# A two-layer WKV and mixture-of-experts kernel: three buffers of k, deferred squares of the ternary weights, routing in one go behind the last logits, expert 0 loaded in the first stage

## Chip, cores, metric

One Trainium2 chip, the kernel runs on one of its cores. Times are device microseconds of one execution. Before the change the median of three runs is 680.5 us (678.88 to 680.7).

## The reference

x has 4 x 512 tokens of 512 channels. Layer 0 mixes along time with a bidirectional decayed sum, and then applies a mixture of experts in which each token goes to one of 8 experts, scaled by its score, besides a shared expert. Layer 1 mixes again with the same second input f, and applies two ternary linear layers with 8-bit activations.

```python
tf = sigmoid(sum(time_emb));  decay = exp(-exp(w)) * (0.5 + 0.5 * tf)
ek = exp(min(k, 30));  ekv = ek * v                     # k = v = f
nf, df = forward scans of ekv, ek;  nb, db = the reverse scans
num = nf + nb - ekv + exp(min(u + k, 30)) * v;  den = df + db - ek + exp(min(u + k, 30))
y = sigmoid(r) * num / max(den, 1e-8) * (0.8 + 0.2 * tf)          # r = x
# layer 0
e = argmax(y @ router_w);  s = sigmoid(max(y @ router_w))
x1 = x + expert_e(y * s) + shared(y)            # each: (silu(a @ gate) * (a @ up)) @ down
# layer 1: y of x1, then bitlinear(gelu(bitlinear(y, w1)), w2), where
rms = rsqrt(max(mean(w * w), 1e-5));  w_quant = clip(round(w * rms), -1, 1) / rms
```

The mean of the squares of w1 and w2 is what the kernel calls the squares.

## The kernel before, in words

Channels lie on the partitions and time along the free axis: 16 chunks of 128 channels x 512 steps per layer (NCH = 16; chunk n of layer 0, chunk 16 + n of layer 1). One chunk passes through three computing engines and two queues. GpSimd clamps k (`guards`, L521), multiplies the sources by it (`sources`, L535), prepares the bonus (`bonus`, L543, in place in k's buffer), adds it to the numerator (`numerator`, L549) and applies the gate (`gated`, L554). ScalarE does the exponentials and `source`, and the tanh of the gate (`gates`, L671). VectorE does the four scans (`scans`, L1123), the reciprocal (`invert`) and the `quotient` (L1153). SyncE's queue loads k (`k_load`, L385), x (`x_load`), one pair of weight tiles per chunk for the squares (L407 to L410) and the shared expert's three matrices (L411). k has two buffers, so the load of k of chunk n waits until the numerator of chunk n - 2 is done.

The program has three stages. The first is a loop of 21 steps z (STEPS_A). Step z scans chunk z (z < 16), steps 18 to 20 scan chunks 16 to 18; from z = 4 on it also does column tile k = z - 4 of the shared expert on TensorE (L973 to L1004). After every fourth one TensorE computes four `down` products (L937), and the next block of tokens begins with its router logits. When the last block's logits are there (k = 12), VectorE turns them into routing: `route_1` (one-hot), then two cumulative products on TensorE (L1005 to L1010, behind the up product), then `route_2` (positions of the 2048 tokens in slot order, and tables). With the positions, GpSimd sends 16 tiles of tokens to their slots with indirect DMAs (`scatter`, L584, in step z = 17), in the same program order as its work on chunks 17 and later. When these have landed, ScalarE's queue loads the first tiles of slots (`xe_load`, L712).

The second stage goes over 23 tiles of slots s: gate, up, transpose and down product of the expert of that tile (`e_gate`, `e_up`, `e_h`, `e_down`, L1031 to L1057), each 8 matmuls of 512 columns, while chunks 19 to 31 of layer 1 run beside it, one for each s, and while ScalarE makes weights ternary: two units for each s below 8. In it GpSimd issues the loads of k itself (L560), the loads of the units and the indirect loads of x. The SyncE queue loads the experts' matrices (`matrix`, L422) in two halves of one buffer; the half of experts 1, 3, 5, 7 is that of the shared expert before. Expert 0 is loaded when SyncE's queue has left its loop of 20 loads of k (L401). The third stage is the ternary feed-forward network of layer 1, 16 tiles of tokens.

All order is written out by hand: each engine's program is one fixed sequence with semaphore waits.

## Time and profile before

| | |
|---|---|
| median of three runs | 680.5 us |
| the profiled execution | 681.54 us, its span 679.8 us |
| busy, share of the span | TensorE 573.5 us (84%), VectorE 487.1 (72%), ScalarE 343.4 (51%), GpSimd 317.5 (47%) |
| chain that ended last | TensorE 61%, issue 15%, GpSimd 10%, VectorE 8%, ScalarE 3%, DMA 2% |
| mean granted TensorE clock | 0.98 |

In the page's 40 slices of 17 us each TensorE is idle in the first three (0 to 57 us), busy for nearly all of the next ten, dips between 210 and 265 us, where routing and scatter lie, and is nearly full from 320 to 545 us. In the timelines below SPq and POOLq are the instructions by which an engine's queue issues DMAs; the bracket at the end of a line is the idle time of that engine before it and what ended it.

### The profile page before, as it was taken

What the parts mean: (1) busy time and instruction counts of PE and PEld (TensorE: products, weight loads), DVE (VectorE), ACT (ScalarE), POOL (GpSimd) and SP (SyncE); (2) the same over time, 40 slices, a digit from 0 to 9 for tenths busy, and PEclk for the clock granted to TensorE, in tenths of its full rate; (3) what the DMA queues carried; (4) which work ended last, traced back from release to release, by engine and by line L of the source; (5) the groups of instructions that cost most, each with busy time, mean ns of one, the idle gap of its engine ahead of it and who ended that gap; (6) DMA issues with size and microseconds to landing.
All of it is one profiled execution on the core that took longest, in us unless ns stands there. A gap on an engine that the chain in (4) does not pass through costs nothing.

```text
span 679.8 us, 7157 instructions
## 1 busy us (share of the span) xinstructions
PE 573.5 (84%) x1827; PEld 267.4 (39%) x1838; DVE 487.1 (72%) x619; ACT 343.4 (51%) x563; POOL 317.5 (47%) x313
## 2 busy tenths in 40 slices
PE   0004989989989976988999799999999967999996
PEld 0002434434434432444444345454444422444442
DVE  5887996998993839887887898911111148999973
ACT  5325445545533143455555533336563158988871
POOL 5537564464551666465676475621001844242200
PEclk9999989999999997998999999999999979999999
DMA  3554325336330437556548738697521974566655
GB/s 113 195 175 154 125 93 161 119 109 223 133 108 0 156 140 289 215 145 216 171 124 263 238 111 270 212 273 249 174 85 35 151 139 77 103 142 129 136 128 140
DMA packets 77846, 105.67 MB, mean 155 GB/s; under 512 B 45552, under 2 KB 45680, under 8 KB 74352
## 3 DMA queue, kind: packets, MB, share of 16 engines
q1 hardware_dynamic: 61632, 68.77, 33.1%
q0 software_dynamic: 9408, 24.12, 14.9%
q10 hardware_dynamic: 6768, 12.32, 5.4%
q8 instruction: 18, 0.29, 0.2%
q14 instruction: 20, 0.16, 0.1%
HBM read 72.43 MB, written 22.54 MB: 140 GB/s over the span
## 4 chain that ended last, share of the span: by engine, by line
PE 61%; issue 15%; POOL 10%; DVE 8%; ACT 3%; DMA 2%; POOLq 0%; ACTq 0%; DVEq 0%; SPq 0%
PE bank L1021 21%; PE bank L1055 11%; PE bank L1099 7%; PE bank L1090 7%; PE bank L944 6%; PE bank L917 4%; POOL slot_rows L586 2%; POOL both L552 2%; PE bank L996 2%; PE bank L985 2%; DVE fwd L1132 1%; DVE fwd L1135 1%; POOL src L541 1%; POOL kT L547 1%; POOL ex L533 1%
## 5 line engine op out<-in xcount | busy, mean ns | idle before, releaser
L1021 PE MATMUL bank<-wexp,work 128*128 x368 | 169.7, 606 | 7.1 <-DMA wexp<-in_expert_w_dram 5.3
L1151 DVE RECIPROCAL both<-both 128x512 f32<-128x512 f32 x32 | 107.1, 3346 | 0.3
L1021 PEld LDWEIGHTS bank<-wexp,work 128*128 128x128 f32 x368 | 69.6, 194 | 88.1 <-issue 88.1
L1177 DVE SCALAR_TENSOR_TENSOR work<-work,bank 128x512 f32<-128x512 f32 x39 | 26.6, 683 | 90.5 <-ACT work L687 90.0
L1055 PE MATMUL bank<-wexp,work 128*128 x184 | 84.9, 605 | 5.7 <-issue 4.2
L541 POOL TENSOR_TENSOR src<-src,kT 128x512 f32<-128x512 f32 x32 | 40.9, 1279 | 95.4 <-ACT src L669 86.9
L660 ACT ACTIVATE ex<-ex 128x512 f32<-128x512 f32 x32 | 20.1, 629 | 99.9 <-POOL ex L532 99.4
L1090 PE MATMUL bank<-region,wexp 128*128 128x512 bf16 x250 | 60.3, 390 | 6.0 <-ACT wexp L861 4.2
L944 PE MATMUL bank<-wexp,region 128*128 128x512 f32 x128 | 58.0, 610 | 7.0 <-DVE region L1194 7.0
L1099 PE MATMUL bank<-region,wexp 128*128 128x512 bf16 x251 | 58.0, 383 | 2.4 <-DMA wexp<-wexp 2.2
L985 PE MATMUL bank<-region,wexp 128*128 128x512 f32 x128 | 58.6, 601 | 0.0
L996 PE MATMUL bank<-region,wexp 128*128 128x512 f32 x128 | 57.6, 592 | 0.0
L687 ACT ACTIVATE work<-bank 128x512 f32<-128x512 f32 x39 | 23.1, 592 | 65.6 <-PE bank L1021 35.9
L1055 PEld LDWEIGHTS bank<-wexp,work 128*128 128x128 f32 x184 | 35.1, 193 | 52.0 <-issue 52.0
L955 PE MATMUL bank<-region,rw 128*32 128x512 f32 x32 | 5.1, 718 | 59.5 <-DVE region L1170 59.5
L734 ACT ACTIVATE work<-bank 128x512 f32<-128x512 f32 x23 | 13.7, 596 | 71.8 <-PE bank L1055 71.8
L861 ACT ACTIVATE wexp<-bank,rsc 128x512 f32<-128x512 f32 x64 | 43.1, 681 | 11.5 <-PE bank L1090 11.4
L552 POOL TENSOR_TENSOR both<-both,kT 128x512 f32<-128x512 f32 x32 | 43.3, 1354 | 9.2 <-DVE both L1141 9.2
L532 POOL TENSOR_SCALAR ex<-kT 128x512 f32<-128x512 f32 x32 | 20.3, 633 | 55.9 <-DMA kT<-in_ft_dram 55.0
L1307 DVE TENSOR_REDUCE sc<-wexp 128x1 f32<-128x1024 f32 x32 | 38.8, 1211 | 4.5 <-ACT wexp L861 4.5
L867 ACT ACTIVATE wexp<-wexp,magic,sc 128x1024 f32<-128x1024 f32 x32 | 39.4, 1233 | 5.1 <-DVE sc L1316 5.0
L547 POOL TENSOR_TENSOR kT<-ex,kT 128x512 f32<-128x512 f32 x32 | 41.1, 1286 | 0.6
(153 smaller groups left out, 969.8 us busy)
## 6 DMA issues: line engine op xcount, KB each, us to landing
wexp<-in_expert_w_dram SPq DMA_DIRECT2D x24, 1024.0 KB, 7.1
slot_rows<-work SPq DMA_DIRECT2D x24, 256.0 KB, 3.3
work<-slot_rows ACTq DMA_DIRECT2D x23, 256.0 KB, 3.0
slot_out<-work ACTq DMA_DIRECT2D x23, 256.0 KB, 4.1
kT<-in_ft_dram SPq DMA_DIRECT2D x20, 256.0 KB, 4.2
tx<-in_xt_dram SPq DMA_DIRECT2D x16, 256.0 KB, 4.3
work<-in_w1t_dram SPq DMA_DIRECT2D x16, 256.0 KB, 2.8
work<-in_w2t_dram SPq DMA_DIRECT2D x16, 256.0 KB, 3.0
```

What stands on the lines that cost most here:

```text
L541: g.tensor_tensor(out=src[:, 1], in0=src[:, 0], in1=kT[:, p], op=ALU.mult).then_inc(s_pre, 1)
L547: g.tensor_tensor(out=kT[:, p], in0=ex[:, p, 1], in1=kT[:, p], op=ALU.mult).then_inc(s_euv, 1)
L552: g.tensor_tensor(out=h_num, in0=h_num, in1=kT[:, n % 2], op=ALU.add).then_inc(s_num, 1)
L861: a_(gel[:, t % 2, j * 512:(j + 1) * 512], HPS[j][:, :], ACT.Gelu, scale=rsc1[:, t:t + 1]).then_inc(s_gelu, 1)
L944: last = mm(down_bank(m)[:, :], shT[:, m // 4 % 2, j, m % 4 * P:(m % 4 + 1) * P], wsh[:, 2, j, :], start=j == 0, stop=j == KF - 1)
L985: last = mm(GPS[k % 2][:, :], wsh[:, 0, j, c * P:(c + 1) * P], yb[:, j, :], start=j == 0, stop=j == KC - 1)
L996: last = mm(UPS[k % 2][:, :], wsh[:, 1, j, c * P:(c + 1) * P], yb[:, j, :], start=j == 0, stop=j == KC - 1)
L1021: last = mm(ps[:, :], xeT[:, s % 2, k, :], wexp[:, bass.ds(at + (m_ * KC + k) * F, F)], start=k == 0, stop=k == KC - 1)
L1055: last = mm(DPS[:, :], heT[:, j, :], wexp[:, bass.ds(at + (2 * KC + j) * F, F)], start=j == 0, stop=j == KF - 1)
L1090: last = mm(HPS[j][:, :], q1T[:, t % 2, k, :], w1T[:, k, j * 512:(j + 1) * 512], start=k == 0, stop=k == KC - 1)
L1099: last = mm(OPS[t % 2][:, :], q2T[:, t % 2, g, :], w2T[:, g, :], start=g == 0, stop=g == KG - 1)
L1151: v_.reciprocal(h_den, h_den).then_inc(s_rec, 1)
```

## The change

- k has three buffers (`kT[:, n % 3]`), so a load waits for the numerator of chunk n - 3. SyncE issues chunk n + 1's load in its iteration n, up to chunk 18 (KSP = 19); from chunk 19 on GpSimd issues them.
- The weight tiles for the squares have two pairs of buffers; the squares of pairs 0 to 4 are computed in steps 2, 3 (two) and 4 (two) instead of one pair per step, the others as before. The shared expert's matrices are loaded in iterations 0 to 2.
- At k = 12 TensorE does only three down products ahead of the last logits; the fourth comes between the logits and their transposition, which now comes ahead of the gate product. The cumulative products follow the gate product. On VectorE the logits and `route_1` come ahead of that step's `gate_t`, and `route_2` right behind it and ahead of `hidden`. On ScalarE one down copy moves behind the copy of the logits.
- The three matrices of expert 0 are loaded in iterations 7 to 9 of SyncE's first loop.

The diff, cut (the new semaphores and repeated index changes are left out):

```diff
@@ -60,6 +60,7 @@
+    KSP = NCH + 3
@@ -82,6 +83,10 @@
+    def squares_in(z):
+
+        return [[], [], [0], [1, 2], [3, 4]][z] if z < 5 else [z]
@@ -121,7 +126,7 @@
-        kT = sb("kT", [P, 2, T])
+        kT = sb("kT", [P, 3, T])
@@ -136,7 +141,7 @@
-        wstat_in = work[:, 4:6, :]
+        wstat_in = [work[:, 4:6, :], work[:, 6:8, :]]
@@ -383,41 +388,20 @@
         @block.sync
         def _(sp):
             def k_load(n):
-                if n >= 2:
-                    sp.wait_ge(s_num, n - 1)
-                sp.dma_start(kT[:, n % 2], f_v[n % NCH]).then_inc(s_k[n % 2], 16)
+                if n >= 3:
+                    sp.wait_ge(s_num, n - 2)
+                sp.dma_start(kT[:, n % 3], f_v[n % NCH]).then_inc(s_k[n % 3], 16)
             def x_load(n):
                 if n >= 2:
                     sp.wait_ge(s_gm, n - 1)
                 sp.dma_start(tx[:, n % 2], xt_v[n]).then_inc(s_x[n % 2], 16)
-            sp.dma_start(par[:, :, :], pvec).then_inc(s_par, 16)
-            k_load(0)
-            k_load(1)
-            x_load(0)
-            x_load(1)
-            sp.dma_start(rw[:, :, :], router).then_inc(s_rw, 16)
-            for n in range(NCH + 4):
-                if n >= 2:
-                    k_load(n)
-                if 2 <= n < NCH:
-                    x_load(n)
-                if n < NCH:
-                    for j, w in enumerate((w_rows(NT + n), w_rows(n))):
-                        if n >= 1:
-                            sp.wait_ge(s_stat, 2 * (n - 1) + j + 1)
-                        sp.dma_start(wstat_in[:, j], w).then_inc(s_ws[j], 16)
-                if 1 <= n <= 3:
-                    sp.dma_start(wsh[:, n - 1], shared_w[n - 1]).then_inc(s_wsh, 16)
-                if n == 4:
-                    sp.wait_ge(s_const, N_CONST)
-                if 4 <= n < NCH:
-                    for s in range(2 * (n - 4), 2 * (n - 4) + 2):
-                        sp.dma_start(rows_v[s], zero).then_inc(s_zero, 16)
-                if NCH - 4 <= n < NCH:
-                    for s in range(NT + 2 * (n - NCH + 4), min(NT + 2 * (n - NCH + 4) + 2, NS)):
-                        sp.dma_start(moe_v[s], zero).then_inc(s_zero, 16)
+            def w_load(n):
+                for j, w in enumerate((w_rows(NT + n), w_rows(n))):
+                    if n >= 2:
+                        sp.wait_ge(s_stat, 2 * (n - 2) + j + 1)
+                    sp.dma_start(wstat_in[n % 2][:, j], w).then_inc(s_ws[n % 2][j], 16)
             def matrix(e, m):
@@ -426,11 +410,40 @@
                 dst = wexp[:, (e % 2) * WE:(e % 2 + 1) * WE].rearrange("p (m k f) -> p m k f", m=3, k=KC)
                 sp.dma_start(dst[:, m], expert_w[e, m]).then_inc(s_wl[m], 16)
+            sp.dma_start(par[:, :, :], pvec).then_inc(s_par, 16)
+            k_load(0)
+            x_load(0)
+            k_load(1)
...
+                if 2 <= n:
+                    x_load(n)
+                for i in squares_in(n):
+                    w_load(i)
+                if n < 3:
+                    sp.dma_start(wsh[:, n], shared_w[n]).then_inc(s_wsh, 16)
+                if n == 4:
+                    sp.wait_ge(s_const, N_CONST)
+                if 4 <= n:
+                    for s in range(2 * (n - 4), 2 * (n - 4) + 2):
+                        sp.dma_start(rows_v[s], zero).then_inc(s_zero, 16)
+                if 7 <= n < 10:
+                    matrix(0, n - 7)
+                if NCH - 4 <= n:
+                    for s in range(NT + 2 * (n - NCH + 4), min(NT + 2 * (n - NCH + 4) + 2, NS)):
+                        sp.dma_start(moe_v[s], zero).then_inc(s_zero, 16)
+            for n in range(NCH + 1, KSP):
+                k_load(n)
+
             def rounds_of(e, row, first):
                 return sp.value_load(tabi[0:1, row, e:e + 1], min_val=first + 1, max_val=first + NS)
@@ -521,35 +534,34 @@
-                if n < NCH + 4:
-                    pool.wait_ge(s_k[p], 16 * (n // 2 + 1))
+                if n < KSP:
+                    pool.wait_ge(s_k[n % 3], 16 * (n // 3 + 1))
-                    pool.wait_ge(s_kp[p], 16 * ((n - NCH - 4) // 2 + 1))
+                    pool.wait_ge(s_kp[n % 3], 16 * ((n - KSP) // 3 + 1))
-                g.tensor_scalar(ex[:, p, 0], kT[:, p], 30.0, -FAR, ALU.min, ALU.max).then_inc(s_grd, 1)
-                g.tensor_scalar(ex[:, p, 1], kT[:, p], u30[:, l, c:c + 1], -FAR, ALU.min, ALU.max).then_inc(s_grd, 1)
+                g.tensor_scalar(ex[:, p, 0], kT[:, n % 3], 30.0, -FAR, ALU.min, ALU.max).then_inc(s_grd, 1)
+                g.tensor_scalar(ex[:, p, 1], kT[:, n % 3], u30[:, l, c:c + 1], -FAR, ALU.min, ALU.max).then_inc(s_grd, 1)
-                p = n % 2
-                g.tensor_tensor(out=src[:, 1], in0=src[:, 0], in1=kT[:, p], op=ALU.mult).then_inc(s_pre, 1)
+                g.tensor_tensor(out=src[:, 1], in0=src[:, 0], in1=kT[:, n % 3], op=ALU.mult).then_inc(s_pre, 1)
-                g.tensor_tensor(out=kT[:, p], in0=ex[:, p, 1], in1=kT[:, p], op=ALU.mult).then_inc(s_euv, 1)
+                g.tensor_tensor(out=kT[:, n % 3], in0=ex[:, p, 1], in1=kT[:, n % 3], op=ALU.mult).then_inc(s_euv, 1)
-                g.tensor_tensor(out=h_num, in0=h_num, in1=kT[:, n % 2], op=ALU.add).then_inc(s_num, 1)
+                g.tensor_tensor(out=h_num, in0=h_num, in1=kT[:, n % 3], op=ALU.add).then_inc(s_num, 1)
...
@@ -558,8 +570,8 @@
-                pool.wait_ge(s_num, n - 1)
-                g.dma_start(kT[:, n % 2], f_v[n % NCH]).then_inc(s_kp[n % 2], 16)
+                pool.wait_ge(s_num, n - 2)
+                g.dma_start(kT[:, n % 3], f_v[n % NCH]).then_inc(s_kp[n % 3], 16)
@@ -601,8 +613,8 @@
-                    if n + 2 >= NCH + 4:
-                        k_load(n + 2)
+                    if n + 3 >= KSP:
+                        k_load(n + 3)
@@ -620,8 +632,8 @@
                         guards(n + 1)
                         sources(n + 1)
                     numerator(n)
-                    if n + 2 < 2 * NCH:
-                        k_load(n + 2)
+                    if n + 3 < 2 * NCH:
+                        k_load(n + 3)
                     if n + 1 < 2 * NCH:
                         bonus(n + 1)
                 if s < NCH - 2:
@@ -676,9 +688,10 @@
                 a_(tx[:, p], tx[:, p], ACT.Identity, scale=osh[:, b:b + 1], bias=osh[:, b:b + 1]).then_inc(s_tx, 1)
             def squares(n):
+                a = n % 2
                 for j in range(2):
-                    act.wait_ge(s_ws[j], 16 * (n + 1))
-                    a_(wstat_in[:, j], wstat_in[:, j], ACT.Square, accum_out=wstat[:, j, n:n + 1]).then_inc(s_stat, 1)
+                    act.wait_ge(s_ws[a][j], 16 * (n // 2 + 1))
+                    a_(wstat_in[a][:, j], wstat_in[a][:, j], ACT.Square, accum_out=wstat[:, j, n:n + 1]).then_inc(s_stat, 1)
             def gate_tanh(k):
                 act.wait_ge(s_g, k + 1)
@@ -795,14 +808,16 @@
                     source(nxt)
                 if 3 <= k < NT - 1 and c == 3:
                     down_copy(done)
-                if 4 <= k < NT and c == 0:
+                if 4 <= k < NT - 4 and c == 0:
                     down_copy(k - 1)
-                if z < NCH:
-                    squares(z)
+                for i in squares_in(z) if z < NCH else ():
+                    squares(i)
                 if 3 <= k < NT - 1 and c == 3:
                     down_copy(done + 1)
                 if 0 <= k < NT and c == 0:
                     logit_copy(k // 4)
+                    if k == NT - 4:
+                        down_copy(k - 1)
                     gate_tanh(k)
                 if z + 1 < NCH:
                     gates(z + 1)
@@ -979,6 +994,9 @@
                     pe.wait_ge(s_wsh, 48)
                 if c == 0:
                     logits(b)
+                if k == NT - 4:
+                    down(k - 1)
+                    logit_rows(b)
                 if k >= 2:
                     pe.wait_ge(s_gt, k - 1)
                 for j in range(KC):
@@ -986,8 +1004,14 @@
                               start=j == 0, stop=j == KC - 1)
                     if j == KC - 1:
                         last.then_inc(s_g, 1)
-                if c == 0:
+                if c == 0 and b < B - 1:
                     logit_rows(b)
+                if k == NT - 4:
+                    pe.wait_ge(s_wsum, 1)
+                    mm(MPS[:, 384:386], ones[:], wsum[:], start=True, stop=True)
+                    pe.wait_ge(s_oh, 1)
+                    mm(MPS[:, 128:256], upper, rt[:, 5, :], start=True, stop=True)
+                    mm(MPS[:, 256:384], ones[:], rt[:, 5, :], start=True, stop=True).then_inc(s_cum, 1)
                 tiles = ytok_tiles(k)
                 y_tr(tiles[0:1])
                 if k >= 2:
@@ -1000,14 +1024,8 @@
                 y_tr(tiles[1:2])
                 y_tr(tiles[2:])
                 if c == 3 and b < B - 1:
-                    for m in range(4 * b, 4 * b + 4):
+                    for m in range(4 * b, 4 * b + (4 if b < B - 2 else 3)):
                         down(m)
-                if k == NCH - FIRST:
-                    pe.wait_ge(s_wsum, 1)
-                    mm(MPS[:, 384:386], ones[:], wsum[:], start=True, stop=True)
-                    pe.wait_ge(s_oh, 1)
-                    mm(MPS[:, 128:256], upper, rt[:, 5, :], start=True, stop=True)
-                    mm(MPS[:, 256:384], ones[:], rt[:, 5, :], start=True, stop=True).then_inc(s_cum, 1)
             down(NT - 4)
             pe.wait_ge(s_sq, 1)
             e_in(0)
@@ -1231,11 +1249,13 @@
                 ks = gated_in(z)
                 if n is not None:
                     scans(n)
+                if k == NT - 4:
+                    logits(k // 4)
+                    route_in()
                 if ks:
                     gate_t(ks[0])
                 if k == NT - 4:
-                    logits(k // 4)
-                    route_in()
+                    route_2(dve, st, v_)
                 if n is not None:
                     invert(n)
                 if ks:
@@ -1249,8 +1269,6 @@
                     hidden(ks[1])
                 if n is not None and z >= NCH:
                     quotient(n)
-                if z == NCH:
-                    route_2(dve, st, v_)
                 if z == NCH + 1:
                     dve.wait_ge(s_cum, 1)
                     v_.tensor_scalar(wq[:, :, 0:1], MPS[:, 384:386].rearrange("p (j o) -> p j o", o=1),
```

## Rows read from the trace of the kernel before

**Rows 1.** Busy time by stretch: us, busy per engine, granted clock, DMA share, GB/s.

```profile
57.00:110.00 53.00, 47.37 (x126) 21.32 (x127) 50.00 (x48) 25.54 (x50) 28.92 (x27) 0.97 0.42 140
398.00:546.00 148.00, 146.35 (x434) 71.48 (x433) 52.27 (x54) 60.62 (x100) 56.16 (x52) 1.00 0.62 176
```

**Rows 2.** List of waits, whole span: us in total, times, longest.

```profile
POOL ex L532 <- DMA kT<-in_ft_dram: 55.0, 20, 6.2
```

**Rows 3.** Timeline of the first stage: start us, us, engine line op.

```profile
18.10 0.33 SPq L388 DMA_DIRECT2D kT<-in_ft_dram  x1
...
19.37 1.26 POOL L547 TENSOR_TENSOR kT<-ex,kT 128x512 f32<-128x512 f32 x1
...
19.52 1.66 DVE L1170 SCALAR_TENSOR_TENSOR region<-both 128x512 f32<-128x512 f32 x1 [0.41 <-POOL both L558]
...
21.10 1.21 DVE L1132 TENSOR_TENSOR_SCAN fwd<-bank,src 128x512 f32<-128x512 f32 x1
...
25.21 0.61 POOL L532 TENSOR_SCALAR ex<-kT 128x512 f32<-128x512 f32 x1 [4.58 <-DMA kT<-in_ft_dram]
...
30.58 0.33 SPq L388 DMA_DIRECT2D kT<-in_ft_dram  x1
```

**Rows 4.** Timeline, a step of the scans that waits for nothing, on VectorE.

```profile
95.52 1.22 DVE L1132 TENSOR_TENSOR_SCAN fwd<-bank,src 128x512 f32<-128x512 f32 x1
...
104.71 0.69 DVE L1170 SCALAR_TENSOR_TENSOR region<-both 128x512 f32<-128x512 f32 x1
105.32 1.22 DVE L1132 TENSOR_TENSOR_SCAN fwd<-bank,src 128x512 f32<-128x512 f32 x1
```

**Rows 5.** Timeline of TensorE, shared experts: first logits, one block's down products.

```profile
59.51 1.94 PE L955 MATMUL bank<-region,rw 128*32 128x512 f32 x8 [59.51 <-DVE region L1170]
...
145.89 14.00 PE L944 MATMUL bank<-wexp,region 128*128 128x512 f32 x32 [2.56 <-DVE region L1194]
```

**Rows 6.** Timeline around the routing.

```profile
194.59 14.00 PE L944 MATMUL bank<-wexp,region 128*128 128x512 f32 x32 [0.96 <-DVE region L1194]
...
213.89 0.69 DVE L1177 SCALAR_TENSOR_TENSOR work<-work,bank 128x512 f32<-128x512 f32 x1 [9.55 <-ACT work L687]
214.49 0.18 DVE L1200 COPY lg<-bank 128x32 f32<-128x32 f32 x1
...
218.64 0.29 DVE L341 COPY work<-bank 128x128 f32<-128x128 f32 x1
...
223.98 1.22 POOL L586 DMA_INDIRECT slot_rows<-ytok,pos  x1 [13.68 <-issue]
...
244.40 0.61 POOL L532 TENSOR_SCALAR ex<-kT 128x512 f32<-128x512 f32 x1
```

**Rows 7.** Timeline of the start of the routed experts.

```profile
248.93 0.63 PE L917 MATMUL bank<-ident,work 128*128 128x128 f32 x4 [2.87 <-ACT wq L822]
...
265.61 13.15 PE L1021 MATMUL bank<-wexp,work 128*128 x24 [5.32 <-DMA wexp<-in_expert_w_dram]
...
273.03 0.68 DVE L1177 SCALAR_TENSOR_TENSOR work<-work,bank 128x512 f32<-128x512 f32 x1
...
280.82 0.74 ACT L669 ACTIVATE src<-ex,cee 128x512 f32<-128x512 f32 x1
```

**Rows 8.** Timeline of the middle of the expert stage.

```profile
348.89 0.74 ACT L669 ACTIVATE src<-ex,cee 128x512 f32<-128x512 f32 x1
...
362.10 0.74 ACT L669 ACTIVATE src<-ex,cee 128x512 f32<-128x512 f32 x1
...
385.42 0.61 POOL L532 TENSOR_SCALAR ex<-kT 128x512 f32<-128x512 f32 x1 [2.75 <-DMA kT<-in_ft_dram]
...
389.33 5.39 PE L1055 MATMUL bank<-wexp,work 128*128 x8 [2.31 <-issue]
```

**Rows 9.** By line, issue to landing: row tiles (L715), then expert matrices (L427).

```profile
DMA to landing us min/median/max: 2.4/3.0/7.8
...
DMA to landing us min/median/max: 5.1/7.1/9.6
```

More of the change, by code:

```diff
@@ L199, in build @@
         s_dec = sem("s_dec")
-        s_k = [sem("s_k0"), sem("s_k1")]
-        s_kp = [sem("s_kp0"), sem("s_kp1")]
+        s_k = [sem(f"s_k{j}") for j in range(3)]
+        s_kp = [sem(f"s_kp{j}") for j in range(3)]
         s_x = [sem("s_x0"), sem("s_x1_")]
-        s_ws = [sem("s_ws0"), sem("s_ws1")]
+        s_ws = [[sem(f"s_ws{a}{j}") for j in range(2)] for a in range(2)]
         s_wsh = sem("s_wsh")
@@ L427, in matrix @@
                 sp.dma_start(dst[:, m], expert_w[e, m]).then_inc(s_wl[m], 16)
+            sp.dma_start(par[:, :, :], pvec).then_inc(s_par, 16)
+            k_load(0)
+            x_load(0)
+            k_load(1)
+            x_load(1)
+            k_load(2)
+            sp.dma_start(rw[:, :, :], router).then_inc(s_rw, 16)
+            for n in range(NCH):
+                if n + 1 >= 3:
+                    k_load(n + 1)
+                if 2 <= n:
[16 more added lines that the diff above has]
+                k_load(n)
             def rounds_of(e, row, first):
                 return sp.value_load(tabi[0:1, row, e:e + 1], min_val=first + 1, max_val=first + NS)
-            for e in range(E):
+            for e in range(1, E):
                 if e == 1:
```

## The prediction, made before the changed kernel was run

> **What bounds the kernel now.** I read the busy time by stretch first, then the list of waits, then the timeline wherever the bounding work changes, and asked at each place which wait ends last.
>
> In the shared-expert stretch TensorE is busy 47.37 of 53 us, and from 398 to 546 us it is busy 146.35 of 148 [rows 1]. So those stretches can only be moved, hardly shortened. The time that can be removed lies ahead of them, at three places. In the list of waits the guards of GpSimd wait 55.0 us in 20 pieces for the load of k [rows 2]; what this is worth depends on where the step around it is the late one.
>
> First stage, before TensorE has any work: the load of k issued at 18.10 us is first used at 25.21, after 4.58 us of idle time, and the next load goes out at 30.58 [rows 3]. That is a loop: load, guards, exponentials, sources, numerator, next load, 12.48 us a turn. VectorE needs 105.32 - 95.52 = 9.80 us for a step in which it waits for nothing [rows 4]. The loads bound this stage, with 2.7 us a step.
>
> Shared experts: the down products of a block start on VectorE's last hidden tile, after 2.56 us of idle time on TensorE at 145.89 [rows 5]; then 14.00 us of products and the next block's first gate product hold up VectorE. One loop through TensorE and VectorE, with no load of k in it. The last of the four down products there, ahead of the last logits, holds up the routing [rows 6].
>
> Experts: the first gate product waits 5.32 us for its matrix [rows 7]. After that the turn is that of ScalarE and GpSimd (source, numerator, load issues, guards, exponentials, hidden copies, source): 362.10 - 348.89 = 13.2 us [rows 8], against three products of 3.5 us and transposes, about 11.8, on TensorE. It ends when the loads of ternary units end, at tile 8; from then TensorE bounds to the end of its stage.
>
> **Part 1, first stage, three buffers.** The scan of chunk 1 starts at 21.10 [rows 3]. The third buffer makes k of chunk n + 1 depend on numerator n - 2, one whole step earlier; its landing, 7.1 us in [rows 3], then has 10 us to hide in. Next late is VectorE. Three steps of 9.80 give 50.5 for the end of quotient 3, so TensorE starts at about 50.6 in place of 59.51 [rows 5]: 8.9. GpSimd's products now fall beside VectorE's work: a quotient takes 0.69 us alone [rows 4] and took 1.66 beside a GpSimd product that ran from 19.37 to 20.63 [rows 3]. A collision costs up to 1.0 us; at none to one in each of three steps I take 0.4 in all: **8.5**, bounds 5.9 and 8.9. The Trainium skill (SBUF — State Buffer, "SBUF: two separate sides") says that a VectorE instruction with two SBUF inputs and a GpSimd instruction exclude each other for the whole instruction. By this rule each step could lose both an addition and a quotient to it, and part 1 would go to its lower bound; the row agrees that they exclude each other.
>
> The squares taken out of steps 0 and 1 lie in ScalarE's idle time and are worth nothing by themselves. Put back in steps 2 to 4, they come behind `source` and ahead of work that is not late: in step 4 ScalarE waits for TensorE's first gate product anyway. If that cover were gone, the one extra pair costs two activations of the size of `source` (0.74, [rows 7]), 1.5 us. SyncE in iteration n no longer waits for squares n - 1, but for n - 2. The matrices of expert 0 (three of 1 MB) are queued behind x and k of their iterations; their landing takes 5.1 to 9.6 us [rows 9] and the next loads have a step of about 11 us: nothing on the path, bounded by the slow rival below.
>
> **Part 2, shared experts.** The loop above is unchanged and starts 8.5 us earlier. 0, with 1.6 either way for TensorE's clock, whose mean of 0.97 over 53 us [rows 1] stands for 0.03 x 53 = 1.6 us.
>
> **Part 3, routing and start of the experts** (times on the clock of before, part 1 apart). Down products start at 194.59 and take 3.5 us each (14.00 for four) [rows 6]. Three of them end at 205.1, the logits take about 1, the fourth ends at 209.6, the transposition about 210.6. VectorE copies logits there in place of 214.49 [rows 6]. `route_1` fits under the gate product, which ends near 214.1; with the small cumulative products and `gate_t` (0.69, [rows 6]) `route_2` starts at 215.3 in place of 218.64. Its length to the first scatter is unchanged (218.64 to 223.98 [rows 6]). The whole chain scatter, guards 17 (244.40 [rows 6]), numerator 16, scans 17 and 18 on VectorE comes **3.3** earlier (bounds 2.5 and 3.9). `hidden` of tile 12 comes some 4 us later, behind `route_2`, but the next gate product does not wait for it and `gate_t` 13 finds its place before 223; TensorE loses 0 to 0.5.
>
> The first transposed slot tile was at 248.93 [rows 7]; now it comes right behind the down product of tile 12, at 246.2. Behind it are three more down products and a second transposition: the first gate product of the experts at about 257.8 in place of 265.61 [rows 7], now without a wait for a matrix. Three products later, 268.3, TensorE waits for VectorE: `gate_t` 16, 273.03 before [rows 7], comes at 269.7, hidden 16 ends at 271.1, and copies of the transposed tile and source 20 follow at about 273.0 in place of 280.82 [rows 7]: 7.8. So the 3.3 of the routing and the matrix together give **7.5**, with 0.3 taken off for two more load issues that GpSimd now makes between numerators 16, 17 and the guards. Bounds: 3.3 (only VectorE's chain counts) and 7.9 (the first gate product).
>
> **Part 4, middle of the experts.** Turn for turn the same instructions, so the 7.5 stay. At tile 8 the guards wait 2.75 us for k; TensorE then stands for 2.31 us, and its next eight matmuls take 5.39 instead of 3.5, at a lower clock [rows 8]. With k there a turn earlier, both go: 2.31 + 1.9 = **4.2**, bounds 0 and 4.7.
>
> **Sum.** 8.5 + 7.5 + 4.2 = 20.2. The profiled execution took 681.54, its span 679.8; 681.5 - 20.2 = 661.3. It lies 1.0 above the median of the runs, 680.5, so the forecast for the median is **660.3**. What a measurement here can tell from no change is about 0.3%, 2 us.
>
> **Rivals.** *The matrices of expert 1 fall into the scatter.* SyncE is out of its loop earlier and sends expert 1's gate and up matrices when the last shared products are done, some 4 us ahead of the load of the first slot tiles. Those land in 3.0 us in the median and in 7.8 at the worst [rows 9]. At the worst the first transposition is 4.8 late, and 4.1 of part 3 is gone, as exponentials 18 stand behind it on ScalarE: 664.4. For: 2 MB more in that stretch. Against: the first use has half a microsecond to spare and the matrices' share of the bytes is soon over. The Trainium skill (DMA: Bandwidth & Descriptors, "Queues, rings and completion order") says that a DMA's semaphore is counted up only after all earlier writes of the same DMA engine, those of other queues too. By that a slot tile would land only with the megabyte in front of it, which is this rival.
>
> *The wait at tile 8 stays* or another takes its place (ScalarE's hidden copies come just as late): 4.2 less, 664.5.
>
> *More comes free.* TensorE's slow spells go with the waits ahead of them (one more of 1.9 in the third tile, 1.6 in the first block): 656.8.
>
> *The first stage gives nothing to the end*: the shared-expert loop is held by something other than its two engines: 668.8.
>
> *Slower.* SyncE is one queue in order. In iterations 7 to 9 it sends 1 MB more each; x of the next chunk is behind it and its gate is needed for the quotient, on VectorE's path. If each megabyte (9.6 us at the worst [rows 9]) is exposed in full, 28.8 us: 689.1. It decides from the point where x lands more than a step after its issue.
>
> **How the numbers follow.** Forecast 0.60; expert 1 in the scatter 0.14; tile 8 0.11; more 0.08; nothing from the first stage 0.04; slower 0.03. The likeliest case by itself has 656 (0.4, 0.4 and 0.5 more in the parts, 1.6 less clock loss, and 1 from the spread of the runs) to 665 (2.6 less in part 1, 1.6 clock, half a microsecond on TensorE). The range 655 to 667 leaves out the last two rivals and the ends of two that meet. Faster 0.96, same 0.01, slower 0.03.
>
> **What would show it.** Right: quotients in the first stage 9.8 to 10.1 us apart; TensorE's first logits at 50 to 52; first scatter at 212 (part 1 included); no wait of the first expert product for its matrix; source 20 at 264 to 265; no DMA wait ahead of guards 27. Wrong: a step of the first stage above 10.5, xe loads that land in more than 5 us, idle time of VectorE ahead of quotients in steps 8 to 10, or TensorE standing at tile 8.

## The result, and the profile after

The changed kernel takes 665.15 us in the median (four runs, 661.5 to 667.5) against 680.6 in the same session; the ratio is 0.9737, interval 0.97 to 0.9774. The forecast of 660.3 was 4.9 too low. The profiled execution is the longest of the four, 667.48 us, with a span of 665.7 and a clock of 0.979; for it the sum had given 661.3. Span against span it gained 14.1, where the sum said 20.2.

The page of the changed kernel, its first part and the group of the down products (busy us, mean ns of one, idle before):

```profile
PE 573.3 (86%) x1827; PEld 269.3 (40%) x1838; DVE 484.1 (73%) x619; ACT 343.3 (52%) x563; POOL 319.8 (48%) x314
...
L959 PE MATMUL bank<-wexp,region 128*128 128x512 f32 x128 | 62.5, 646 | 9.2 <-DVE region L1212 9.2
```

TensorE does the same work in the same busy time. What fell is idle time, and where it fell is read from the timelines. The first stage (answers to [rows 3, 5]), the issues of SyncE ahead of the late load of k in the kernel before:

```profile
15.92 0.33 SPq L410 DMA_DIRECT2D work<-in_w1t_dram  x1
16.53 0.33 SPq L410 DMA_DIRECT2D work<-in_w2t_dram  x1
16.90 0.43 SPq L412 DMA_DIRECT2D wexp<-in_shared_w_dram  x1
18.10 0.33 SPq L388 DMA_DIRECT2D kT<-in_ft_dram  x1
```

And the same place, a later quotient and the first logits in the kernel after:

```profile
18.00 0.33 SPq L393 DMA_DIRECT2D kT<-in_ft_dram  x1
...
19.71 0.43 SPq L404 DMA_DIRECT2D work<-in_w1t_dram  x1
...
20.66 0.43 SPq L428 DMA_DIRECT2D wexp<-in_shared_w_dram  x1
...
29.94 0.69 POOL L546 TENSOR_SCALAR ex<-kT,u 128x512 f32<-128x512 f32 x1
30.23 0.94 DVE L1188 SCALAR_TENSOR_TENSOR region<-both 128x512 f32<-128x512 f32 x1
...
51.35 1.08 PE L970 MATMUL bank<-region,rw 128*32 128x512 f32 x4 [51.35 <-DVE region L1188]
```

A step now takes 10.0 to 10.1 us (scans at 21.00, 31.09, 41.13) and TensorE starts at 51.35, 8.2 earlier. But look at what else differs: before, two weight tiles and a shared matrix are issued just ahead of k, which takes 7.0 us to land; after, k goes first, they follow, and it lands in 2.5. The experiments come back to that.

TensorE in the shared experts, and the start of the routed experts (rows 5 to 7):

```profile
87.17 14.00 PE L959 MATMUL bank<-wexp,region 128*128 128x512 f32 x32 [2.80 <-DVE region L1212]
...
135.28 15.70 PE L959 MATMUL bank<-wexp,region 128*128 128x512 f32 x32 [2.80 <-DVE region L1212]
...
185.09 13.64 PE L959 MATMUL bank<-wexp,region 128*128 128x512 f32 x24 [2.80 <-DVE region L1212]
...
214.31 1.22 POOL L598 DMA_INDIRECT slot_rows<-ytok,pos  x1 [10.45 <-issue]
...
231.74 24.37 SPq L411 DMA_DIRECT2D wexp<-in_expert_w_dram  x3
...
233.71 0.97 POOL L598 DMA_INDIRECT slot_rows<-ytok,pos  x1 [0.30 <-issue]
...
239.39 1.20 ACTq L728 DMA_DIRECT2D work<-slot_rows  x2
...
242.89 1.09 PE L932 MATMUL bank<-ident,work 128*128 128x128 f32 x4 [3.21 <-issue]
243.77 4.68 PE L959 MATMUL bank<-wexp,region 128*128 128x512 f32 x8
...
252.21 0.71 ACT L681 ACTIVATE src<-ex,cee 128x512 f32<-128x512 f32 x1
...
255.59 10.46 PE L1039 MATMUL bank<-wexp,work 128*128 x24
...
270.37 1.97 PE L932 MATMUL bank<-ident,work 128*128 128x128 f32 x8 [3.88 <-DVE work L1212]
...
272.87 0.71 ACT L681 ACTIVATE src<-ex,cee 128x512 f32<-128x512 f32 x1
```

Three things are to be seen. Four tiles of down products take 14.0 at full clock and three 10.5; here the second pass takes 15.7 and the third 13.64, 4.8 us lost behind the idle time in the brackets. The first scatter is 9.7 earlier than before, at 214.31; with 8.2 from the first stage that leaves 1.5 of the routing's 3.3. And ScalarE loads the slot tiles 5.7 us after the last scatter is issued (before: 246.09 after 243.36, 2.7): the list of the line says why.

```profile
L598 POOL DMA_INDIRECT slot_rows<-ytok,pos x16: 969/969/1220, 214.3 to 233.7; - x16
...
DMA to landing us min/median/max: 2.7/2.8/6.6
```

The slowest scatter took 6.6 us from issue to landing; before it was 3.8. Two matrices of expert 1, 1 MB each, are issued at 231.74 and behind it, in the middle of the last scatters. Source 20 comes at 272.87, 7.95 earlier than before in place of the 16.0 that parts 1 and 3 had promised.

In the middle (answers to [rows 8]) the wait for k is gone:

```profile
378.55 0.74 ACT L681 ACTIVATE src<-ex,cee 128x512 f32<-128x512 f32 x1
378.62 3.60 PE L1073 MATMUL bank<-wexp,work 128*128 x8
...
382.05 3.60 PE L1039 MATMUL bank<-wexp,work 128*128 x8
```

The gate product behind it was at 394.55: 12.5 earlier, 4.5 more than source 20.

### The profile page after: what moved, and what is told of

It is laid out like the page before. It is cut to its first block, busy times and chain, and to the rows that moved or that the text cites. A ratio compares the mean times of both kernels' runs of the same rounds, so it can differ in the third digit from the quotient of the medians.

```text
span 665.7 us, 7157 instructions
## 1 busy us (share of the span) xinstructions
PE 573.3 (86%) x1827; PEld 269.3 (40%) x1838; DVE 484.1 (73%) x619; ACT 343.3 (52%) x563; POOL 319.8 (48%) x314
## 4 chain that ended last, share of the span: by engine, by line
PE 63%; DVE 15%; issue 10%; POOL 7%; ACT 2%; DMA 1%; DVEq 0%; ACTq 0%; POOLq 0%
PE bank L1039 20%; PE bank L1073 11%; PE bank L1108 8%; PE bank L959 7%; PE bank L1117 7%; PE bank L932 4%; PE bank L1003 3%; PE bank L1020 3%; DVE both L1169 2%; DVE fwd L1150 2%; DVE fwd L1153 2%; POOL both L564 2%; POOL slot_rows L598 2%; DVE both L1159 1%; POOL src L553 1%
## 5 line engine op out<-in xcount | busy, mean ns | idle before, releaser
L1039 PE MATMUL bank<-wexp,work 128*128 x368 | 167.6, 600 | 1.9 <-issue 1.9
L1073 PE MATMUL bank<-wexp,work 128*128 x184 | 83.0, 594 | 3.1 <-issue 1.6
L959 PE MATMUL bank<-wexp,region 128*128 128x512 f32 x128 | 62.5, 646 | 9.2 <-DVE region L1212 9.2
L959 PEld LDWEIGHTS bank<-wexp,region 128*128 128x128 f32 x128 | 26.0, 208 | 44.4 <-issue 31.8
```

The costliest lines, as they stand in the source:

```text
L959: last = mm(down_bank(m)[:, :], shT[:, m // 4 % 2, j, m % 4 * P:(m % 4 + 1) * P], wsh[:, 2, j, :], start=j == 0, stop=j == KF - 1)
L1039: last = mm(ps[:, :], xeT[:, s % 2, k, :], wexp[:, bass.ds(at + (m_ * KC + k) * F, F)], start=k == 0, stop=k == KC - 1)
L1073: last = mm(DPS[:, :], heT[:, j, :], wexp[:, bass.ds(at + (2 * KC + j) * F, F)], start=j == 0, stop=j == KF - 1)
```

## The experiments

All ratios are to the kernel before on the same chip. The first four runs were on one chip, the next four on a second and the last four on a third; the kernel before took 682.7, 683.3 and 681.6 us there. So medians of two groups can differ by a microsecond or two through the chip alone, and where a small difference is read across groups, it is read from two profiles at the same clock.

**The changed kernel again.**

> The changed kernel once more, to set the three edits of it below against a time from the same chip. Expected: 663 to 667 us, span end some 14 us ahead of the kernel before; and since its times spread over 6 us (661.5 to 667.5) where the kernel before spreads over 3, the three passes of down products (13.6, 14.0 and 15.7 us for 24, 16 and 16 products in the profiled run) should come out differently from one profile to the next if the spread is TensorE's clock.

664.47 us (661.4 to 671.4), ratio 0.9727 (0.9683 to 0.9772). Its profiled execution has a span of 660.3 and a clock of 0.99, and the passes are all at full clock:

```profile
87.77 14.00 PE L959 MATMUL bank<-wexp,region 128*128 128x512 f32 x32 [2.80 <-DVE region L1212]
...
135.88 14.00 PE L959 MATMUL bank<-wexp,region 128*128 128x512 f32 x32 [2.80 <-DVE region L1212]
...
184.00 10.57 PE L959 MATMUL bank<-wexp,region 128*128 128x512 f32 x24 [2.80 <-DVE region L1212]
```

The same program with the same idle time of 2.80 us keeps the full clock in one execution and loses 4.8 us in another. So the 10 us over which this kernel's times spread hold several such throws, and a comparison of two profiles must first ask for the clock in each.

**Expert 1's matrices held back.**

```diff
                 if e == 1:
                     sp.wait_ge(s_g, NT)
+                    sp.wait_ge(s_xe[0], 16)
+                    sp.wait_ge(s_xe[1], 16)
```

> One more wait: SyncE sends expert 1's gate and up matrices only when the first two slot tiles have landed. Theory (the matrices fall into the scatter: in the changed kernel they are sent at 231.7 and 235.5 while sixteen scatters of 0.25 MB are under way, and the slowest scatter takes 6.6 us where it took 3.8): the loads of the slot tiles are sent about 3 us earlier, the first transposition comes at about 240 in place of 242.9, source 18 and everything behind it some 2 to 3 us earlier, and the total falls by 2 to 4 us. Rival (the loads come late because ScalarE or the scatter's own issue is late): the landing of the last scatter stays at 6 us and the total stays within 1 us. Slower rival: expert 1's first product now waits for its matrix, which shows as a DMA wait on TensorE.

661.23 us (657.8 to 662.4), ratio 0.9677 (0.9636 to 0.9718): 3.2 us below the run beside it.

```profile
L600 POOL DMA_INDIRECT slot_rows<-ytok,pos x16: 966/970/1220, 214.1 to 233.5; - x16
...
DMA to landing us min/median/max: 2.7/2.7/3.8
```

```profile
236.23 0.33 ACTq L730 DMA_DIRECT2D work<-slot_rows  x1
...
239.30 0.60 PE L934 MATMUL bank<-ident,work 128*128 128x128 f32 x4
...
239.71 11.29 SPq L411 DMA_DIRECT2D wexp<-in_expert_w_dram  x3
...
247.10 0.71 ACT L683 ACTIVATE src<-ex,cee 128x512 f32<-128x512 f32 x1
```

Its scatters are issued within 0.2 us of those of the first profile. The slowest lands in 3.8 again, the slot tile is loaded 3.2 earlier, TensorE stands nowhere ahead of the transposition, and source 18 is 5.1 earlier. A part of the 5.1 is the clock: from the first scatter to source 18 it takes 37.90 us in the first profile, 36.69 in that of the repeated run and 33.01 here. The intervals of the two ratios overlap, so it is these rows that carry the theory, with 3.7 us against the repeated run. TensorE never waits for the matrix of expert 1.

**Ten overwritten products ahead of each pass.**

```diff
+            def fill(m):
+                if m >= 2:
+                    pe.wait_ge(s_dn, m - 1)
+                for j in range(10):
+                    mm(down_bank(m)[:, :], wsh[:, 2, 0, 0:P], wsh[:, 2, 1, :], start=True, stop=True)
...
                 if c == 3 and b < B - 1:
+                    fill(4 * b)
```

> Ten more matrix products of 128x512 (weights times weights, their result is overwritten) ahead of each pass of down products, where TensorE stands 2.80 us for VectorE's hidden product in each of the first three passes. Theory (the clock falls because TensorE stands there, and 1.7 to 3.1 us of each pass go to slow products): the passes of 16, 16 and 24 products take 7.0, 7.0 and 10.5 us in place of 14.0, 15.7 and 13.6 as far as half-speed products made them long; the end comes 2 to 5 us earlier and the spread of the times shrinks. Price: ten products of 0.21 us are 2.1 us in a gap of 2.8, so nothing if they run at full clock, 1.5 us per pass if they run at half. Rival (the clock falls for another reason, or the products are long for another reason): the passes stay as long as they are, and the total stays or rises by up to 4 us.

679.46 us (677.0 to 681.8), ratio 0.9953: 15 us slower than the changed kernel. The price was mis-sized. A product of 128x512 in this type is two records and takes 0.87 us (16 products in 13.90), not 0.21; the lengths that the text gives for full clock are wrong by the same reading. Ten are 8.7, less the gap of 2.8 that is 5.9 a pass and 17.7 in three. The passes come out at 13.90, 13.90 and 10.46. What is missing of the 17.7, 2.7 us, I put down to the clock; no run shows it by itself.

**Two buffers of k.** All indices `n % 3` back to `n % 2`, the loads one numerator later, KSP = 20.

> The changed kernel with two buffers of k instead of three, all else kept (deferred squares, routing, expert 0 early). Theory (third buffer = part 1 and part 4 of the sum): the end comes 8 to 9 us (first stage) and 4.5 us (tile 8) later, 12 to 13 us above the changed kernel, close to 677 us, with TensorE's first logits back at 58 to 60 and TensorE standing some 2 us at tile 8. Rival (the deferred squares or the order of the first loads brought the first stage's gain): the first logits stay below 54 and only the 4.5 of tile 8 are lost. Rival (the first stage's gain is given back in the middle whatever its size): the total is less than 8 us above the changed kernel.

666.74 us (663.0 to 672.3), ratio 0.9784 (0.973 to 0.9838): only 2.3 above the changed kernel, where the theory had said 12 to 13.

```profile
17.86 0.33 SPq L393 DMA_DIRECT2D kT<-in_ft_dram  x1
...
20.61 0.80 POOL L544 TENSOR_SCALAR ex<-kT 128x512 f32<-128x512 f32 x1 [0.22 <-DMA kT<-in_ft_dram]
...
50.99 1.94 PE L969 MATMUL bank<-region,rw 128*32 128x512 f32 x8 [50.99 <-DVE region L1187]
...
248.93 1.31 SPq L411 DMA_DIRECT2D wexp<-in_expert_w_dram  x3
...
374.99 5.39 PE L1072 MATMUL bank<-wexp,work 128*128 x8 [2.33 <-issue]
```

The theory of part 1, that the third buffer brings the first stage's gain, falls. With two buffers k is issued at 17.86, behind the numerator as before, and its guards run at 20.61, not at 25.21 [rows 3]. The wait at tile 8 is back, as said. And the two buffers hide it: SyncE stands in front of k loads until 248, so expert 1's matrices go out well behind the slot tiles.

**Three buffers, the squares back in their steps** (`squares_in` returns `[z]`).

> The changed kernel with three buffers of k, but the squares of chunk n in step n again, two sets of weights in flight. The run with two buffers reached the first logits at 50.99, as early as the changed kernel (51.35), so the third buffer alone is not the cause. Two theories. (a) Either is enough: before, k of the next chunk was sent at 18.10 behind 1.5 MB (two weight loads and a shared matrix, sent at 15.9 to 16.9) and landed in 7.1 us, where the two-buffer run has nothing ahead of it and 2.4 us; with a third buffer k is sent a step earlier and may take 7. Then the first logits stay at 51 to 52 and the total within 1 us of the changed kernel. (b) The deferral is what counts and two pairs of squares in steps 0 and 1 cost time of their own on ScalarE: the first logits come at 53 or later and the total is 2 us or more above it.

First logits at 51.38, as (a) said, but not for its reason:

```profile
5.95 0.43 SPq L404 DMA_DIRECT2D work<-in_w1t_dram  x1
...
6.90 0.43 SPq L428 DMA_DIRECT2D wexp<-in_shared_w_dram  x1
...
18.03 0.33 SPq L393 DMA_DIRECT2D kT<-in_ft_dram  x1
```

With a second pair of weight tiles the loads of pair 1 no longer wait for the squares of pair 0. They and the shared matrix go out at 5.95 to 6.90 instead of 15.92 to 16.90, and the k behind them lands in 2.7 us. So here too nothing stands in front of k, and whether a third buffer would be enough with the queue as before is shown by no run. The time is 669.22 us (664.6 to 672.6), ratio 0.9798 (0.9747 to 0.9849), not within 1 us of the changed kernel; 2 us or more above it was what (b) had said. The profiled execution is the fastest (span 662.8, all passes at full clock); in it source 18 is at 249.14, 2.3 behind the repeated run, after TensorE has stood 4.08 us ahead of the slot tile's transposition. Five of the six executions have a granted clock of 0.972 to 0.982, the profiled one 0.987; why is open.

**The deferral and the new order of the first loads**, on the kernel before. The run also has the second pair of weight tiles, and it sends the shared matrices an iteration earlier.

> The kernel before with nothing changed but the squares of the first steps (deferred, two sets of weights) and the order of the first loads; two buffers of k, old routing, expert 0 at its old place. Theory: the queue in front of k was the first stage's loss, so the first logits come at 51 and the whole first part of the gain is there without the third buffer: 680.6 less 8.5, near 672. The tile 8 wait stays and expert 1's matrices stay behind the slot tiles. Rival (the first stage's gain needs the third buffer after all): first logits at 58 to 60, total within 2 us of the kernel before.

673.71 us (671.2 to 675.1), ratio 0.9846 (0.9798 to 0.9894): 9.6 below the 683.3 beside it. First logits at 51.19. The landing of k in the first 50 us, before and in this run:

```profile
L388 SPq DMA_DIRECT2D kT<-in_ft_dram x5: 328/328/424, 1.3 to 43.0; - x5
...
DMA to landing us min/median/max: 5.0/7.0/7.4
```

```profile
L393 SPq DMA_DIRECT2D kT<-in_ft_dram x6: 328/372/467, 1.3 to 47.0; - x6
...
DMA to landing us min/median/max: 2.5/3.8/5.4
```

The first stage's whole gain is here without the third buffer. What this run, the one with two buffers and the one with early squares have in common is the queue: the 1.5 MB that the kernel before issues 1.2 to 2.2 us ahead of k's 256 KB are no longer there. Which of the three edits to the loads (deferral, second pair, earlier shared matrices) would do it alone was not tried.

**The routing in two pieces again, matrices held.** The three routing hunks of the diff are undone.

> The run with the held matrices, with the routing in its two pieces behind the gate product as before. Theory: without the matrices in the scatter, the routing's 3.3 us count in full, so this is 3 us later than the held run from the first scatter on, and 2.5 to 3.5 us in the total. Rival: the routing in one go gives nothing to the end (VectorE does the same work in another order and the down product of tile 11 moves behind the logits at a cost of its own): the total within 1 us of the held run.

664.12 us (660.7 to 669.2), ratio 0.9728 (0.967 to 0.9785); the held run has 0.9677. By the clean profiles (this one and the next, both at 0.99): third pass at 184.37 and 184.60, first scatter 213.78 and 210.73, span 659.8 and 656.4. With the 0.2 between the passes taken off, the scatter is 3.3 later and the end 3.6. The theory holds.

**Held, and three products ahead of each pass**: both edits, `range(3)`.

> The held run with three matrix products (overwritten) ahead of each pass of down products, 3 x 0.87 = 2.6 us in gaps of 2.80; the ten of the other run were sized wrongly by me (0.87 us each, not 0.21) and cost 3 x 5.9 us, of which the clock gave back 2.7. Theory (TensorE's idle time ahead of the passes makes the clock fall in some executions, as the passes of 13.6 and 15.7 us against 10.5 and 14.0 show): the passes take 14.0, 14.0 and 10.5 and the total is 1.5 to 3.5 us below the held run, with a smaller spread. Rival (it falls all the same, or the fill delays the passes): within 1 us of the held run or above it.

658.19 us (656.6 to 659.7), ratio 0.963 (0.9583 to 0.9677), 3.0 below the held run. Windows of TensorE over the three passes, of the held run and of this one (us, busy, granted clock, DMA share, GB/s):

```profile
87.00:102.00 15.00, 15.00 (x41) 1.00 0.68 237
135.00:151.00 16.00, 15.91 (x36) 0.89 0.46 166
185.00:199.00 14.00, 14.00 (x32) 0.78 0.05 19
```

```profile
88.00:103.00 15.00, 14.77 (x41) 1.00 0.70 243
136.00:151.00 15.00, 14.77 (x41) 1.00 0.53 185
184.00:196.00 12.00, 11.77 (x33) 1.00 0.09 22
```

0.89 and 0.78 are windows of which a part ran at 1.2 GHz instead of 2.4. With the gap filled TensorE stands 0.23 us ahead of a pass and every pass is at full clock.

**Filled, not held.**

> The changed kernel with the three overwritten products ahead of each pass of down products, but with expert 1's matrices sent when they were (not held). Against the held and filled run (658.2) this prices the collision with TensorE's clock quiet. Theory (slot tiles wait for the megabytes): the first two slot tiles are loaded 3 us later, source 18 comes 3 to 5 us later and the total is 3 to 5 us above the held and filled run, near 662. Rival (what the hold gave was mostly clock): within 1.5 us of it.

661.53 us (660.2 to 662.1), ratio 0.9707 (0.968 to 0.9734). Span 660.1 against 656.4 for the held one, both at a clock of 0.99: the collision costs **3.7** (4.1 with the 0.4 by which this run's third pass is earlier taken off). The medians differ by 3.3 and the ratios by 5 us, on two chips. The fill by itself takes 1.4 (by the ratios) to 2.9 us (by the medians) off the changed kernel. It takes nothing off an execution whose passes are at full clock anyway: the repeated run's profile has a span of 660.3, this one 660.1. The times of this run spread over 2 us, those of the repeated run over 10 (4 without its longest execution).

**Held and filled, two buffers of k.**

> The held and filled run with two buffers of k in place of three. This prices the third buffer alone, since neither the clock ahead of the passes nor the matrices of expert 1 hide it. Theory (with the squares deferred the third buffer is needed at tile 8 only, and at one like it late in the second layer): the first logits stay at 51, guards 27 wait for k again and TensorE stands 2.3 us there, and the total is 4 to 7 us above the held and filled run. Rival (the wait at tile 8 has other cover now): within 1.5 us of it.

663.5 us (661.9 to 665.4), ratio 0.9737 (0.9707 to 0.9766), 5.3 above the held and filled run (7 by the ratios); spans 662.3 and 656.4, at clocks of 0.982 and 0.99. From source 27 to source 28, in tile 8, it takes 13.91 us against 11.50, and from 30 to 31 13.93 against 10.75. So the third buffer is worth its place, but from tile 8 on: the first logits are at 51.15 without it. The 5.3 hold the clock as well, so they are the third buffer's price to within some 2 us.

**Held and filled, expert 0 late.**

> The held and filled run with the three matrices of expert 0 sent behind the last loads of k on SyncE, as before the change. Theory (sent late they meet the slot tiles and the first expert product waits): SyncE is free for them when numerator 16 is done at about 237, so the first expert product at 252 may just not wait, but 3 MB stand ahead of k and of slot tiles 2 and 3: 0 to 3 us later in the total. Rival (expert 0 early is what saved the wait of 5.4 us that the run with the deferral alone still shows ahead of its first expert product): 5 us later.

658.92 us (657.8 to 660.6), ratio 0.9672 (0.9644 to 0.97), 0.7 above (2.9 by the ratios), spans 657.3 and 656.4. Source 31 comes at 402.24 and 402.30, so up to there expert 0's late load costs nothing. My working was off: with three buffers SyncE has issued its last k long before, and sends the three matrices at 190.15, ahead of the scatter. The rival with its 5 us is out. The wait of 5.41 us ahead of the first expert product is seen in the run with the deferral on the kernel before, which has two buffers and expert 0 late; what early loads are worth there was not run.

**Four more products ahead of the first hidden transposition.**

```diff
                 if s + 1 < NS:
                     e_gate(s + 1)
+                if s == 0:
+                    for j in range(4):
+                        mm(UPS[1][:, :], xeT[:, 0, 0, :], xeT[:, 0, :, :].rearrange("p k t -> p (k t)"), start=True, stop=True)
```

> The held and filled run with four more overwritten products where TensorE stands 3.90 us ahead of the first hidden transposition of the experts (261.92), after which eight transpositions took 1.97 in place of 1.04 and eight products 4.36 in place of 3.6. Theory (the clock falls with that wait too): 4 x 0.87 = 3.5 us fit into the gap, both groups go back to 1.04 and 3.6 and the total falls by 1 to 2 us, near 656.7. Rival (VectorE's chain is what counts there, and the four products only get in the way): within 0.7 us of the held and filled run or above it.

656.34 us (656.0 to 658.2), ratio 0.964 (0.9613 to 0.9667).

```profile
260.37 1.10 PE L934 MATMUL bank<-ident,work 128*128 128x128 f32 x8 [0.46 <-DVE work L1226]
262.00 3.70 PE L1049 MATMUL bank<-wexp,work 128*128 x8 [0.54 <-issue]
```

Both groups are at full clock, and from the third pass to source 20 it takes 79.16 us against 79.82. This 0.7 is what is shown; the medians differ by 1.9 but the ratios (0.964 and 0.963) not at all, as this chip was the faster one for the kernel before too. With the held and filled run it is the fastest version, 3.6% below the kernel before, where the changed kernel is 2.6% below.

## Why the prediction was right or wrong

**Part 1** (8.5). TensorE started 8.2 earlier, so the size was right, and the cause was wrong. The step that failed: the third buffer was to give k's landing, "7.1 us in [rows 3]", 10 us to hide in, and the changes to the weight loads were put at nothing: "The squares taken out of steps 0 and 1 lie in ScalarE's idle time and are worth nothing by themselves", and that SyncE no longer waits for squares n - 1 got no price. True of ScalarE, not of the queue: two weight loads and a shared matrix went from in front of k. With these gone, two buffers give the first logits at 50.99 and 51.19, and three with early squares 51.38. I took k's landing of 7.1 us as a property of the load, where it was what stood ahead of it: with nothing ahead a k lands in 2.5 us. That 8.5 came out near 8.2 was luck as far as the cause goes: once k is on time, by whatever edit, VectorE's step of 9.80 is what is left. The collision of the quotient with a GpSimd instruction (a guard, not a product) cost 0.25 a step (0.94 in place of 0.69), 0.75 in three steps where I took 0.4. The Trainium skill (SBUF — State Buffer, "SBUF: two separate sides") calls this a lock for a whole instruction. In the rows the quotient overlaps the guard by 0.40 and is 0.25 longer, so the lower bound of 5.9 that the rule would have given did not come.

**Part 2** (0 within 1.6). Right in kind, too narrow in size. 4.8 us of slow products in the profiled execution, none in the repeated one, and 1.7 in the profile of before.

**Part 3** (7.5) is the part that failed, by two things that together hid the routing's gain. The routing's 3.3 were there: 3.3 at the scatter and 3.6 at the end once the clock is quiet. But the step "now it comes right behind the down product of tile 12, at 246.2" left out that the slot tiles wait for the scatter, and the scatter shares its DMA engines with what SyncE sends. That was the first rival, with a chance of 0.14 and a price of 4.1; measured 3.7 by the filled pair and 3.2 by the medians of the unfilled one. Only its place was another: the megabytes hit the scatters (6.6 in place of 3.8) rather than the loads of the slot tiles behind them. The Trainium skill (DMA: Bandwidth & Descriptors, "Queues, rings and completion order") lets a semaphore count only behind the earlier writes of the same DMA engine; the trace agrees in direction: the longest landing of a scatter is 6.6 us with the megabytes in flight and 3.8 without them. Whether the order of the writes or the shared bandwidth does it, the rows do not tell. I should have given this rival more: the diff moves SyncE out of its k waits, and these had kept expert 1's matrices back beyond the end of the scatter. With both disturbances gone (held and filled) source 20 is at 264.42; the forecast was 264 to 265.

**Part 4** (4.2). Measured 4.5 by the gate product against source 20, and no wait for k in tile 8. (The text calls the guards there 27; by the loop they are those of chunk 28.) The buffer also saves 3.2 us from source 30 to 31, where the guards had waited 2.22 us for k at 422.16; I had not looked there, but little of it reaches TensorE: from the gate product behind tile 8 to the last down product of the experts (544.09 before, 531.14 after) the change gives 0.45.

**The total.** At source 20 the profiled run is 8.1 us behind the forecast. The held and filled run is 0.4 ahead of the forecast there; against it 3.6 are lost ahead of the first scatter (214.31 against 210.73), to the clock, and 4.9 between scatter and source 20, to the collision and the slow products behind its wait. Part 4 came out 0.3 larger, and behind it the kernel gained 1.6 that the sum did not have (0.45 in the rest of the experts, 1.1 in the last stage, whose cause is open); so 20.2 became 14.1. The medians are 4.9 above the forecast, and 3.7 of that is the collision. How much is the clock cannot be told from them: the kernel before pays for it too, and the gains behind source 20 stand against it. The profile of the repeated run, with no slow pass, has a span of 660.3, 0.7 above the 659.6 of the sum: collision and unforeseen gains nearly cancel there.

The slow rival (28.8 us by expert 0's megabytes ahead of x) did not come: VectorE waits ahead of no quotient of steps 8 to 10, and expert 0 early or late makes no difference up to source 31.

Of the signs named, quotients 10.04 apart, first logits at 51.35, no wait of the first expert product and no wait for k in tile 8 came as said; the first scatter (214.31, said 212) and source 20 (272.87, said 264 to 265) did not.

## What to carry to other kernels

A landing time read from a trace belongs to the queue as it stood, not to the transfer: before buying a buffer for a late load, look at what was issued in the two microseconds ahead of it, and move that. When an edit frees an in-order queue, list everything behind it and ask what it was being held back from; a wait that looks like a loss may be the only thing that orders two transfers. And where an engine stands a few microseconds ahead of dense matrix work, test a fill that fits the gap: here three products in a gap of 2.80 us cost nothing, while ten cost 15 us. The times then spread less, and further comparisons are sharper.

## What the runs showed of the hardware

- The same idle time of 2.80 us ahead of a pass left TensorE at full clock in one execution (10.57 us for three tiles) and at half for a while in another (13.64). A fill that leaves 0.23 us of it kept the clock in every profiled pass, fifteen of fifteen in the five runs that have it. Without a fill six of 21 profiled passes were slow, in seven profiles of changed kernels with idle times of 2.80 to 3.19 us there. The times of one version spread over 2 to 3.5 us with the fill of three and over 4 to 10 without one.
- 2 MB sent by one queue stretch the slowest scatter of another queue from 3.6 to 3.8 us (nine profiles) to 6.3 to 6.9 (the five in which expert 1's matrices fall among the scatters), in a stretch where the DMA engines had been busy for some 0.5 of the time.
- k's 256 KB take 2.5 us from issue to landing with nothing ahead and 7.0 behind 1.5 MB.
- A quotient of 0.69 us on VectorE takes 0.94 beside a GpSimd guard that began 0.3 us earlier, and 1.66 beside a GpSimd product.
